# Sixteen heads of probabilities, turnings in 64-row halves and new orders of work in a decoder layer on eight cores

## The chip, the cores and the metric

The kernel runs on the eight cores of one Trainium2 chip. Each core works on four of the 32 batches and none talks to another. The metric is the device time of the slowest core in microseconds (us), median over runs.

## What is computed

One decoder layer in float32 on x and ctx of shape 32 x 256 tokens x 256. It has three parts, each added to its input after a layer norm of that input:

```python
x = x + attn(layernorm(x))            # spectral attention
x = x + xattn(layernorm(x), ctx)      # 16 heads, softmax over 256 keys
x = x + ffn(layernorm(x))             # token-shifted, gated

# attn: q, k, v = unit(x Wq^T + bq), unit(... Wk ...), unit(... Wv ...)   unit: f = fft(.); ifft(f / (|f| + eps))
#       out = unbind(cumsum over tokens(bind(k, v)), q)                   bind: product of spectra; unbind: with the conjugate
# xattn: Q = h Wq + bq; K = ctx Wk + bk; V = K Wv + bv
#        O = Q + softmax(Q K^T / 4) V, per head of width 16
#        O = layernorm(O); O = O + gelu(O Wo + bo); O = layernorm(O)
# ffn: xr, xk = mixes of x and of x one token earlier
#      out = sigmoid(xr Wr^T) * (relu(xk Wk^T)^2 Wv^T)
```

## The kernel before

A batch is two tiles of 128 tokens by 256 columns. Nothing is scheduled at run time: each engine has its own hand-set list of calls, one function per step and batch, and semaphores join the lists. An engine works its list strictly in order, so a call that waits holds all calls behind it. `b` is the batch, 0 to 3.

**The steps of one batch.** `h_norm`, `turn_h` and `h_turned_out` normalise x and turn it (transpose it on TensorE, copy it from PSUM on ScalarE). `spec_kv` and `spec_q` multiply by weights that `fold` has joined with the Fourier matrix. `squares_added`, `log_squares`, `magnitudes`, `log_magnitudes`, `log_kv` and `inverses` make one over the magnitudes; `kv_real`, `kv_imag`, their `_sum` parts, `bind` and `unit` make the products. `cumsum`, `sums_out`, `g_real`, `g_imag` and their sums, `turn_g`, `inverse` and `residual` give x1. Then `h2_norm`, `turn_h2`, `proj_q`, `turn_q`; `proj_k` and `proj_v` work from ctx. `q_out_of`, `k_high`, `k_low`, `q_low` write q and k in a high and a low part, and SyncE's DMAs put the parts into `q_stack` and `k_stack` (`stack_q_hi`, `stack_k_lo` and so on, two to four DMAs each). These stacks have three places (R = 3), so that the stacks of batch 3 wait for the last `exp_scores` of batch 0.

**Attention.** `max_scores(b, j)` makes the scores of two heads, each in 64 rows of the array, for VectorE's `maxima`. GpSimd's `m_parts` cuts the maxima in three, `turn_m` turns them, `stack_m` puts them into the stack; `exp_scores(b, j)` then makes scores less the maximum for ScalarE's `exps`, which writes two heads into `probs`. `probs` holds 8 heads, so `exps(b, j)` waits until `attend` has read the heads of four pairs before. `attend(b, g)` works on four heads in 32 columns each. `values_out`, `turn_o`, `one_over_sums`, `take_heads` and `add_heads` bring the result to `o_sb`.

**The rest.** `o_stats`, `o_moments`, GpSimd's `f_inv_std`, `on_norm`, `turn_on`, `on_out`, `proj_o`, `gelu_out`; `scale_on`, `add_gelu`, `o2_stats`, `centre`, `x2_sum`; `h3_norm`, `turn_h3`, `h3_out`, `difference`, `mix_r`, `mix_k`, `ffn_r`, `ffn_k`, `relu_out`, `k_squared`, `ffn_v`, `tanh_out`, `gate`, `y_sum`, `store_y`. `halve_wv` halves the last weight once, ahead of `ffn_v(0)`. Exponentials and gelu need different tables of ScalarE, so each `gelu_out` among the `exps` costs a load on the way in and one on the way out.

**Banks.** Each PSUM result goes to a bank out of the tables `BANK`, `N_PAIR` and `T_PAIR`, and `take` waits until its last reader has emptied it. Work on 64 rows (`max_scores`, `exp_scores`), on 32 columns (`attend`) and on the full array are three ways of using TensorE; its list changes between them 64 times.

**The start.** `keep_warm(30, 7)` issues 30 matmuls of 256 columns on zeros ahead of `fold(0)`. SyncE loads weights, x and ctx in its list's order; `load_c(2)` waits for `proj_k(0)`.

## Time and profile before

| | us |
|---|---|
| median of 3 runs | 175.56 (173.79 to 175.64) |
| the profiled execution | 175.33 |
| its span on the slowest core (core 4) | 172.6 |
| spans of the cores | 167.8 to 172.6 |
| TensorE, VectorE, ScalarE, GpSimd busy on core 4 | 155.0, 133.9, 111.1, 71.9 |

The span is from the first to the last instruction of a core; the time has some 2.7 us around it. Busy time of TensorE is that of matmuls whose ends are modelled and overlap, so it reads high: what counts is when one starts after another. A time in brackets behind a row of the timeline is how long the engine was idle before it, with the engine that it waited for. The granted clock is a share of 2.4 GHz: 0.5 in a stretch is the lower level, 1.2 GHz.

### The profile page before, as it was taken

What the parts mean: (1) busy time and instruction counts of PE and PEld (TensorE: products, weight loads), DVE (VectorE), ACT (ScalarE), POOL (GpSimd) and SP (SyncE); (2) the same over time, 40 slices, a digit from 0 to 9 for tenths busy, and PEclk for the clock granted to TensorE, in tenths of its full rate; (3) what the DMA queues carried; (4) which work ended last, traced back from release to release, by engine and by line L of the source; (5) the groups of instructions that cost most, each with busy time, mean ns of one, the idle gap of its engine ahead of it and who ended that gap; (6) DMA issues with size and microseconds to landing.
All of it is one profiled execution on the core that took longest, in us unless ns stands there. A gap on an engine that the chain in (4) does not pass through costs nothing.

```text
span 172.6 us, 3241 instructions; the slowest of 8 cores (167.8 to 172.6 us)
## 1 busy us (share of the span) xinstructions
PE 155.0 (90%) x1058; PEld 110.6 (64%) x1058; DVE 133.9 (78%) x323; ACT 111.1 (64%) x170; POOL 71.9 (42%) x140
## 2 busy tenths in 40 slices
PE   7949999999999999799999969999789986799980
PEld 5648576777867767577675645756645664578860
DVE  0587698957498999998889755999796949778743
ACT  2016688995897882758888874998789474652220
POOL 6020602084408898973400417263733153551220
PEclk9969999999999999999999987999969999999997
DMA  4883996202763516006206560000000000000131
GB/s 107 239 265 117 252 331 230 54 7 68 214 180 91 156 33 177 5 10 188 56 28 182 155 164 1 4 2 6 9 0 2 0 0 4 0 2 0 61 122 61
DMA packets 14644, 15.46 MB, mean 90 GB/s; under 512 B 1502, under 2 KB 13086, under 8 KB 14622
## 3 DMA queue, kind: packets, MB, share of 16 engines
q1 hardware_dynamic: 14628, 15.27, 30.6%
q8 instruction: 8, 0.13, 0.3%
q14 instruction: 8, 0.07, 0.2%
HBM read 6.10 MB, written 1.05 MB: 41 GB/s over the span
## 4 chain that ended last, share of the span: by engine, by line
PE 60%; DVE 14%; ACT 8%; issue 7%; DMA 5%; POOL 3%; SPq 2%; ACTq 0%; DVEq 0%; POOLq 0%
PE banks L617 17%; PE banks L775 8%; PE banks L657 8%; DVE neg_max L1433 8%; PE banks L609 7%; PE banks L758 5%; DMA cT<-in_ctx 4%; PE banks L592 4%; PE banks L735 3%; PE banks L822 2%; PE banks L600 2%; POOL unit_q L413 1%; DMA k_stack<-k_parts 1%; ACT probs L1135 1%; PE banks L637 1%
## 5 line engine op out<-in xcount | busy, mean ns | idle before, releaser
L1433 DVE TENSOR_REDUCE neg_max<-banks 128x4 f32<-128x1024 f32 x32 | 37.6, 1214 | 6.3 <-PE banks L735 6.3
L1135 ACT ACTIVATE probs<-banks 128x1024 f32<-128x1024 f32 x32 | 31.3, 1026 | 5.2 <-PE banks L758 3.7
L775 PE MATMUL banks<-probs,v_sb 128*32 128x256 f32 x256 | 19.0, 427 | 0.5 <-ACT probs L1135 0.5
L758 PE MATMUL banks<-q_stack,k_stack 64*128 64x256 f32 x128 | 15.0, 324 | 1.8 <-ACT probs L1135 1.4
L657 PE MATMUL banks<-wf,hT 128*128 128x512 f32 x32 | 15.1, 598 | 0.0
L758 PEld LDWEIGHTS banks<-q_stack,k_stack 64*128 64x128 f32 x128 | 9.8, 192 | 8.2 <-ACT probs L1135 3.5
L735 PE MATMUL banks<-k_stack,q_stack 64*128 64x256 f32 x128 | 13.4, 307 | 1.4 <-DMA k_stack<-k_parts 1.2
L735 PEld LDWEIGHTS banks<-k_stack,q_stack 64*128 64x128 f32 x128 | 9.3, 188 | 5.4 <-issue 2.7
L775 PEld LDWEIGHTS banks<-probs,v_sb 128*32 128x32 f32 x256 | 7.6, 120 | 7.3 <-issue 2.8
L413 POOL TENSOR_TENSOR unit_q<-bound,kv 128x512 f32<-128x512 f32 x4 | 5.3, 1327 | 14.4 <-ACT bound L1165 8.0
L609 PE MATMUL banks<-cT,wk_sb 128*128 128x256 f32 x32 | 9.1, 435 | 2.3 <-DMA cT<-in_ctx 2.3
L1793 POOL TENSOR_TENSOR var_eps<-moments,eps_sb 128x2 f32<-128x2 f32 x8 | 1.6, 204 | 20.9 <-DVE moments L1372 20.9
L1827 POOL TENSOR_TENSOR small<-small,half_neg 128x2 f32<-128x2 f32 x12 | 9.0, 749 | 1.5
L617 PE MATMUL banks<-wvf_sb,qT 128*128 128x256 f32 x32 | 7.8, 386 | 1.9 <-ACT wvf_sb L1191 1.1
L609 PEld LDWEIGHTS banks<-cT,wk_sb 128*128 128x128 f32 x32 | 7.1, 224 | 3.6 <-DMA wk_sb<-in_wk 2.5
L1095 ACT ACTIVATE k_parts<-banks,cols 128x256 fp32r<-128x256 f32 x8 | 3.4, 482 | 8.6 <-PE banks L609 8.6
L617 PE MATMUL banks<-wo_sb,nT 128*128 128x256 f32 x32 | 7.9, 389 | 0.9 <-ACT nT L1159 0.9
L657 PEld LDWEIGHTS banks<-wf,hT 128*128 128x128 f32 x32 | 5.7, 190 | 4.7 <-issue 4.3
L609 PE MATMUL banks<-h2T,wq_sb 128*128 128x256 f32 x32 | 7.8, 387 | 0.6 <-ACT h2T L1091 0.6
L822 PE MATMUL banks<-h,wkf_sb 128*128 128x256 f32 x32 | 7.6, 381 | 0.6 <-DVE h L1558 0.6
L617 PEld LDWEIGHTS banks<-wvf_sb,qT 128*128 128x128 f32 x32 | 5.8, 190 | 3.6 <-issue 2.9
L617 PE MATMUL banks<-idft_sb,gT 128*128 128x256 f32 x32 | 7.7, 384 | 0.1
(179 smaller groups left out, 376.3 us busy)
## 6 DMA issues: line engine op xcount, KB each, us to landing
k_stack<-k_parts SPq DMA_DIRECT2D x24, 128.0 KB, 3.0
q_stack<-q_parts SPq DMA_DIRECT2D x24, 128.0 KB, 2.4
x_sb<-in_x SPq DMA_DIRECT2D x4, 256.0 KB, 5.9
cT<-in_ctx SPq DMA_DIRECT2D x4, 256.0 KB, 4.2
out_rows<-x_sb SPq DMA_DIRECT2D x4, 256.0 KB, 2.1
spec<-in_attn_w SPq DMA_DIRECT2D x3, 256.0 KB, 6.4
...
```

The costliest lines, as they stand in the source:

```text
L413: eng.tensor_tensor(o2[:], gelu[:], scaled[:], ALU.add).then_inc(o2_done, 1)
L592: last = pe.transpose(to[:, c * S + s * P:c * S + (s + 1) * P], source[:, s, c * P:(c + 1) * P], ident)
L609: last = pe.matmul(to[:, m * S:(m + 1) * S], weight[:, c, m * P:(m + 1) * P], right[:, c], start=(m == 0 and c == 0), stop=(c == DC - 1), ...
L617: last = pe.matmul(to[:, s * D:(s + 1) * D], left[:, c, s * P:(s + 1) * P], right[:, c], start=(s == 0 and c == 0), stop=(c == DC - 1), sk ...
L657: last = pe.matmul(to, hT[:, c, s * P:(s + 1) * P], wf[:, c, 0:2].rearrange("p i n -> p (i n)"), start=(c == 0), stop=(c == DC - 1), skip_ ...
L735: last = pe.matmul(to[:, 512 * c + s * S:512 * c + (s + 1) * S], q_stack[here, b % R, j, s * P:(s + 1) * P], k_stack[here, b % R, j], star ...
L758: last = pe.matmul(to[:, 512 * c + s * S:512 * c + (s + 1) * S], k_stack[here, b % R, j, s * P:(s + 1) * P], q_stack[here, b % R, j], star ...
L775: last = pe.matmul(to[2 * DH * j:2 * DH * (j + 1), (g % 2) * S:(g % 2 + 1) * S], v_sb[:, b % R, s, h], probs[:, h % 8, s], start=(s == 0), ...
L822: last = pe.matmul(to[:, m * S:(m + 1) * S], wkf_sb[:, c, m * P:(m + 1) * P], xk[:, c], start=(m == 0 and c == 0), stop=(c == DC - 1), ski ...
L1135: act.activation(probs[:, 2 * (j % 4):2 * (j % 4) + 2].rearrange("p h s n -> p (h s n)"), pairs[T_PAIR[b][j]][:], ACT.Exp, scale=SOFTMAX_S ...
L1433: v.tensor_reduce(neg_max[:, b % R, :, 2 * j:2 * j + 2].rearrange("p s c -> p c s"), pairs[N_PAIR[b][j]][:].rearrange("p (c s n) -> p c s ...
L1827: pool.tensor_tensor(f_rstd[:, n], f_var[:, n], half_neg[:], ALU.pow).then_inc(f_rstd_done[n], 1)
```

## The change

- **Probabilities.** `spec`, `sq`, `mag` and `mag2` are cut from one tile `spectral`. From batch 1 on, the first four pairs of heads go there (`more_probs`), the others to `probs`. Thus `exps` of batches 1 to 3 waits for `attend` eight pairs before, not four.
- **Turnings.** Where a turning's bank number is 8 or more, it is made as two halves of 64 rows into the two banks of a pair. This is so for `turn_m(0)`, `turn_m(2)` and `turn_on(0)` alone. With it and the new order, the list changes between the three ways 51 times.
- **The end.** `ffn_v(3)`, `gate(3)`, `y_sum(3)` and `store_y(3)` are each made in two halves of 128 tokens.
- **No fillers.** `keep_warm(30, 7)` is gone.
- **Orders.** All five lists and the bank tables are new. On VectorE, x's statistics and `h_norm(0)` stand ahead of `row_sums_of(0)`. On SyncE, `load_x(0)` is first, and the later weights (`load_ffn`) and `fill_pad_rows` stand ahead of `load_c(1)`, `stack_k_lo(0)` and `stack_k_hi(0)`.
- **Between engines.** From GpSimd to VectorE: `log_kv(1)`, `kv_real_sum(1)`, `kv_real(2)`, `g_real(1)`, `g_imag_sum(1)`, all of g for batch 2, `add_heads(2, 0)`, `add_gelu(1)`, `add_gelu(2)`. From VectorE to GpSimd: `kv_imag_sum(0)`, `bind(1)`, `g_real_sum(3)`, `q_low(2)`, `add_heads(2, 1)`; `y_sum` 0 against 2. From VectorE to ScalarE: `h2_norm(0)`, `on_out(0)`, `on_norm(2)`, `h3_norm(3)`, `relu_out(1)`, `relu_out(2)`.
- **halve_wv** moves from behind `k_squared(0)` to between the exponentials of batch 2.

The core of the diff; the rest is of the same kind:

```diff
@@ helpers
+        def turned_into(i, n, dt=F32):
+            if i < 8:
+                return bank(i).bitcast(dt)[:, 0:n]
+            return pairs[i - 8][:].bitcast(dt).rearrange("p (h k n) -> p k h n", h=2, n=P // 2)[:, 0:n // P]
...
+        more_probs = cut(spectral[:], 0, 8, ST, S)
...
+        def probs_of(b, j):
+            tile = more_probs if b > 0 and j < 4 else probs
+            return tile[:, 2 * (j % 4):2 * (j % 4) + 2]
...
+        def y_half(eng, b, s):
+            eng.wait_ge(gated_done, b + s + 1)
+            eng.wait_ge(h3_done, b + 1)
+            eng.tensor_tensor(x_sb[:, b, s], gated[:, s], x_sb[:, b, s], ALU.add).then_inc(y_done, 1)
@@ SyncE
+            load_x(0)
             load_aw(0)
             load_dft()
             load_consts()
-            load_x(0)
+            load_c(0)
             load_aw(1)
             load_raw(0)
-            load_c(0)
             load_aw(2)
             load_squares()
             load_x(1)
+            load_x(2)
+            load_x(3)
+            load_raw(1)
+            load_ffn(0)
+            load_ffn(1)
+            fill_pad_rows()
+            load_c(1)
             load_idft()
...
+            load_ffn(2)
+            stack_k_lo(0)
+            load_ffn(3)
+            stack_k_hi(0)
+            load_c(2)
...
-            load_ffn(1)
             stack_m(1)
+            stack_k_hi(3)
             clear_m(3)
-            stack_k_hi(3)
@@ TensorE
+            def turn_block(i, k, block, square):
+                if i < 8:
+                    return pe.transpose(bank(i).bitcast(block.dtype)[:, k * P:(k + 1) * P], block, square)
+                half = P // 2
+                for h in range(2):
+                    here = slice(h * half, (h + 1) * half)
+                    last = pe.transpose(bank(2 * (i - 8) + h).bitcast(block.dtype)[:, k * half:(k + 1) * half], block[here],
+                                        square[here, here])
+                return last
...
+            def ffn_v_half(b, s):
+                to = bank(BANK["ffn_v_half"][s])
+                take((BANK["ffn_v_half"][s],), gated_done, b + s + 1)
...
-            keep_warm(30, 7)
             fold(0)
...
             proj_o(2)
+            ffn_r(0)
+            turn_h3(1)
             ffn_k(0)
-            turn_h3(1)
-            ffn_r(0)
             turn_on(3)
             proj_o(3)
+            ffn_v(0)
             ffn_k(1)
-            ffn_v(0)
+            ffn_r(1)
             turn_h3(2)
             ffn_v(1)
-            ffn_r(1)
             ffn_k(2)
...
-            ffn_v(3)
+            ffn_v_half(3, 0)
+            ffn_v_half(3, 1)
@@ ScalarE, exps
-                need(act, pv_done, (HP * b + j - 4) // 2 + 1)
+                if b == 0:
+                    need(act, pv_done, (j - 4) // 2 + 1)
+                elif b > 1 or j >= 4:
+                    act.wait_ge(pv_done, (HP * (b - 1) + j) // 2 + 1)
...
+            on_norm(2)
             values_out(3, 0)
             values_out(3, 1)
             on_out(2)
             gelu_out(2)
             h3_norm(1)
+            on_norm(3)
             h3_out(1)
-            on_norm(3)
+            tanh_out(0)
             on_out(3)
+            relu_out(0)
+            k_squared(0)
             gelu_out(3)
...
```

## Rows read from the trace of the kernel before

**Rows 1.** The page: span, busy times, and DMA rate in 40 equal slices.

```profile
span 172.6 us, 3241 instructions; the slowest of 8 cores (167.8 to 172.6 us)
PE 155.0 (90%) x1058; PEld 110.6 (64%) x1058; DVE 133.9 (78%) x323; ACT 111.1 (64%) x170; POOL 71.9 (42%) x140
...
GB/s 107 239 265 117 252 331 230 54 7 68 214 180 91 156 33 177 5 10 188 56 28 182 155 164 1 4 2 6 9 0 2 0 0 4 0 2 0 61 122 61
```

**Rows 2.** Span and mean granted clock of core 1.

```profile
core 1: 167.8 us, clock 0.997
```

**Rows 3.** Windows, core 4: length; PE, PEld, DVE, ACT, POOL busy; clock; DMA.

```profile
55.00:98.00 43.00, 41.07 (x361) 28.96 (x360) 39.97 (x60) 31.56 (x51) 24.46 (x44) 1.00 0.35 96
98.00:107.00 9.00, 7.65 (x74) 4.55 (x74) 4.27 (x9) 5.84 (x10) 4.02 (x8) 0.81 0.35 94
107.00:135.00 28.00, 25.91 (x267) 16.80 (x264) 24.70 (x67) 24.37 (x29) 13.58 (x30) 0.94 0.01 4
135.00:168.60 33.60, 28.75 (x136) 22.85 (x134) 24.59 (x68) 14.36 (x25) 11.72 (x21) 1.00 0.07 24
```

**Rows 4.** Source line 626 on core 1: ns minimum, median, maximum; first, last start.

```profile
L626 PE MATMUL banks<-still x30: 273/421/421, 1.0 to 6.8; 128*128 128x256 bf16 x30
```

**Rows 5.** Timeline of TensorE on core 4: start, length, what, idle before.

```profile
10.81 3.40 PE L609 MATMUL banks<-cT,wk_sb 128*128 128x256 f32 x8 [2.32 <-DMA cT<-in_ctx]
...
16.49 3.67 PE L657 MATMUL banks<-wf,hT 128*128 128x512 f32 x8
...
100.48 0.51 PE L735 MATMUL banks<-k_stack,q_stack 64*128 64x256 f32 x4 [1.22 <-DMA k_stack<-k_parts]
...
103.03 3.32 PE L775 MATMUL banks<-probs,v_sb 128*32 128x256 f32 x32
...
140.90 0.63 PE L592 MATMUL banks<-squares_sb,g_cross 128*128 128x128 f32 x4 [0.54 <-ACT g_cross L1146]
...
143.95 0.63 PE L592 MATMUL banks<-squares_sb,on 128*128 128x128 f32 x4 [0.69 <-ACT on L1146]
...
150.27 1.96 PE L617 MATMUL banks<-wvf_sb,qT 128*128 128x256 f32 x8 [1.08 <-ACT wvf_sb L1191]
...
160.47 1.89 PE L617 MATMUL banks<-wvf_sb,qT 128*128 128x256 f32 x8
162.19 1.89 PE L822 MATMUL banks<-h,wkf_sb 128*128 128x256 f32 x8
```

**Rows 6.** Timeline of ScalarE on core 4.

```profile
37.90 0.86 ACT L1095 ACTIVATE k_parts<-banks,cols 128x256 fp32r<-128x256 f32 x2
```

**Rows 7.** Operations by line and shape on core 4: busy us, mean ns.

```profile
L1146 ACT ACTIVATE on<-o_sb,small 128x256 f32<-128x256 f32 x4 | 2.2, 591 | 0.5 <-POOL small L1830 0.5
...
L1159 ACT ACTIVATE nT<-banks,one 128x512 f32<-128x512 f32 x2 | 1.4, 687 | 0.9 <-PE banks L592 0.9
...
L371 DVE TENSOR_TENSOR g_cross<-sums,unit_q 128x256 f32<-128x256 f32 x2 | 0.8, 419 | 0.0
```

**Rows 8.** Timeline of the DMA issues of SyncE on core 4.

```profile
86.23 1.56 SPq L511 DMA_DIRECT2D q_stack<-mT  x2
...
89.76 2.57 SPq L470 DMA_DIRECT2D k_stack<-k_parts  x4
```

**Rows 9.** Timeline of TensorE on core 1: scores, scores, then a full-array product.

```profile
77.88 0.40 PE L735 MATMUL banks<-k_stack,q_stack 64*128 64x256 f32 x4
78.12 0.40 PE L758 MATMUL banks<-q_stack,k_stack 64*128 64x256 f32 x4
78.45 1.13 PE L796 MATMUL banks<-wo_sb,factors 128*128 128x256 f32 x4
```

**Rows 10.** Timeline of GpSimd on core 4: add_gelu(2).

```profile
139.91 1.26 POOL L413 TENSOR_TENSOR unit_q<-bound,kv 128x512 f32<-128x512 f32 x1 [5.37 <-issue]
```

**Rows 11.** Timeline of VectorE on core 4: the last gate.

```profile
168.68 0.69 DVE L1576 SCALAR_TENSOR_TENSOR gated<-x,banks 128x512 f32<-128x512 f32 x1 [2.25 <-PE banks L617]
```

More of the change, by code:

```diff
@@ L45 @@
     "fold": (0, 0, 3),
-    "turn_h": (2, 3, 6, 7),
-    "spec_q": (2, 0, 6, 0),
-    "cumsum": (1, 3, 1, 0),
-    "turn_g": (3, 4, 5, 1),
-    "inverse": (1, 1, 4, 1),
-    "turn_h2": (3, 1, 0, 6),
-    "proj_q": (1, 4, 0, 6),
-    "turn_q": (3, 4, 0, 6),
-    "proj_k": (1, 5, 2, 5),
-    "proj_v": (4, 0, 0, 2),
-    "turn_m": (1, 1, 7, 1),
-    "sum_wo": (0,),
-    "turn_on": (2, 3, 1, 1),
-    "proj_o": (3, 3, 3, 3),
-    "turn_h3": (5, 1, 1, 0),
-    "ffn_k": (0, 1, 1, 7),
-    "ffn_r": (2, 5, 5, 0),
-    "ffn_v": (0, 4, 6, 1),
-    "spec_kv": ((2, 3), (5, 7), (2, 0), (3, 5)),
-    "turn_o": ((7, 6), (7, 3), (1, 3), (2, 0)),
-    "attend": ((1, 7), (7, 2), (2, 0), (4, 0)),
+    "turn_h": (2, 4, 7, 1),
+    "spec_q": (5, 1, 7, 1),
+    "cumsum": (0, 4, 3, 4),
+    "turn_g": (7, 3, 5, 1),
+    "inverse": (3, 1, 1, 1),
+    "turn_h2": (7, 1, 5, 2),
+    "proj_q": (7, 0, 0, 3),
+    "turn_q": (0, 0, 0, 3),
+    "proj_k": (1, 5, 0, 1),
+    "proj_v": (6, 2, 4, 6),
+    "turn_m": (8, 1, 10, 6),
+    "sum_wo": (1,),
+    "turn_on": (8, 0, 0, 1),
+    "proj_o": (0, 0, 7, 2),
+    "turn_h3": (2, 7, 1, 4),
+    "ffn_k": (0, 2, 0, 5),
+    "ffn_r": (6, 0, 5, 6),
+    "ffn_v": (3, 1, 4),
+    "ffn_v_half": (7, 0),
+    "spec_kv": ((0, 4), (2, 3), (4, 2), (1, 3)),
+    "turn_o": ((2, 3), (2, 0), (1, 0), (1, 6)),
+    "attend": ((0, 2), (2, 3), (1, 7), (3, 2)),
 }
 N_PAIR = (
[4 rows of a table removed]
[4 rows of a table added]
 )
 T_PAIR = (
[4 rows of a table removed]
[4 rows of a table added]
 )
@@ L836, in ffn_v @@
                 full_rows_times(bank(BANK["ffn_v"][b]), k2, wvf_sb, vf_mm)
-            keep_warm(30, 7)
+            def ffn_v_half(b, s):
+                to = bank(BANK["ffn_v_half"][s])
+                take((BANK["ffn_v_half"][s],), gated_done, b + s + 1)
+                if s == 0:
+                    pe.wait_ge(k2_done, b + 1)
+                for c in range(DC):
+                    last = pe.matmul(to[:, 0:D], k2[:, c, s * P:(s + 1) * P], wvf_sb[:, c], start=(c == 0), stop=(c == DC - 1),
+                                     skip_group_check=True)
+                last.then_inc(vf_mm, 1)
             fold(0)
@@ L1276, in _ @@
             exps(1, 4)
-            values_out(1, 0)
             exps(1, 5)
@@ L1286, in _ @@
             exps(2, 1)
+            q_rows_out(3)
             exps(2, 2)
+            on_out(0)
             exps(2, 3)
+            gelu_out(0)
+            halve_wv()
             exps(2, 4)
-            gelu_out(0)
             exps(2, 5)
             exps(2, 6)
+            m_rows_out(3)
+            values_out(2, 0)
             exps(2, 7)
-            values_out(2, 0)
-            m_rows_out(3)
             gelu_out(1)
@@ L1302, in _ @@
             exps(3, 4)
+            h3_out(0)
             exps(3, 5)
@@ L1311, in _ @@
             h3_norm(1)
+            on_norm(3)
             h3_out(1)
-            on_norm(3)
+            tanh_out(0)
             on_out(3)
+            relu_out(0)
+            k_squared(0)
             gelu_out(3)
-            relu_out(0)
-            tanh_out(0)
-            k_squared(0)
-            halve_wv()
             h3_norm(2)
+            relu_out(1)
+            h3_out(2)
             k_squared(1)
-            h3_out(2)
             tanh_out(1)
+            h3_norm(3)
+            relu_out(2)
             h3_out(3)
@@ L1638, in _ @@
             x1_moments(1)
+            q_low(v, 0)
+            v_out(0)
+            v_out(1)
             k_low(2)
+            g_imag(v, 2)
+            g_real(v, 2)
+            g_imag_sum(v, 2)
+            g_real_sum(v, 2)
+            maxima(0, 0)
             squares_added(3)
-            maxima(0, 0)
             maxima(0, 1)
             maxima(0, 2)
+            v_out(2)
             maxima(0, 3)
-            v_out(2)
-            g_real_sum(v, 2)
             maxima(0, 4)
+            residual(2)
+            x1_stats(2)
+            x1_moments(2)
             maxima(0, 5)
```

448 lines of the change are left out of this document (220 added, 228 removed), and 16 rows, old and new, of tables (N_PAIR, T_PAIR).

## The prediction, made before the changed kernel was run

> **What bounds the kernel now.** I read the page first: TensorE is busy 155.0 of 172.6 us, but its busy time reads high, so the question is where it stands idle and what it waits for [rows 1]. Next the cores: core 1 needs 167.8 us at a clock of 0.997, core 4 172.6 [rows 1, 2]. Then the windows of core 4. The missing clock is 9 x (1 - 0.81) = 1.7 us of full-speed time in 98 to 107 and 28 x 0.06 = 1.7 us in 107 to 135; a third such stretch lies ahead of 14 us [rows 3]. So the 4.8 us between the two cores is mostly time at the lower level. By stage [rows 3]: from 55 to 98 VectorE, which reduces the maxima, is busy 40.0 of 43 us and TensorE 41.1; from 98 to 135 TensorE and ScalarE share the limit (33.6 and 30.2 of 37); from 135 on TensorE is busy 28.8 of 33.6, no other engine more than 25, and TensorE's idle time is the latency of batches 2 and 3. The timeline of TensorE names those waits: 1.22 us for a DMA into k_stack, 0.69 us for `on_norm(3)`, 1.08 us for `halve_wv`; at the start it waits 2.32 us for ctx and then does `proj_k(0)` in 3.40 us at the lower level [rows 5]. One such call takes 162.19 - 160.47 = 1.72 us at full clock.
>
> **The change, step by step**, against the profiled execution's 175.33 us.
>
> *Head, +1.0 (0 to +2.3).* Without fillers TensorE does nothing before `fold(0)`. The fillers themselves ran at the lower level: 421 ns each, against 273 for the last, over 5.8 us [rows 4]. On core 4 this bought nothing, since `proj_k(0)` still ran low. `proj_k(0)` waits for the same bytes as before (ctx and wk change places), so it starts near 10.8 again, low. If the clock is up after it, as on core 4, the cost is nothing. If it stays low until `spec_kv(0, 0)`, the calls between 14.2 and 16.5 take 2.3 us more. I take +1.0, because now there is less work ahead of it than before. `fold(0)` comes later, as x's statistics are ahead of it on VectorE; the 2.32 us wait for ctx hides that, and with that cover gone each further microsecond counts in full. SyncE's earlier load of x(0) costs nothing in the same cover.
> The Trainium skill (TensorE: Matmul & The Clock Gate, What's actually happening) says that the low clock is the resting state and that activity lifts it. The fillers' 421 ns agree. By that rule every core, also those that started at full clock, is low from its first matmul until it has worked for a while: with the head's upper end in place of +1.0 the sum is 173.1, by the rows of core 4 alone 171.8.
>
> *55 to 98 us, +0.5 (-1.9 to +0.9).* VectorE gets g of batch 2: six operations of 0.42 us where it had one, +2.1 us [rows 7]. It loses `g_real_sum(3)` (0.4) and `q_low(2)`, twice as wide (0.8): net +0.9, with 3.0 us idle there. Nothing usable of that idle time is +0.9. The other end is all of TensorE's 1.93 us idle gone, because `residual(2)` now stands ahead of three maxima and g(2) is three times shorter than on GpSimd. VectorE is the fuller engine here, so I stay on the loss side. g(1) adds 1.3 us ahead of 55, where VectorE has some 16 us idle (133.9 less 93.5 in the four windows is 40 of the first 55, the last 1.4 included): nothing; +1.3 without that cover.
>
> *The stall at 100 us and its low clock, -2.6 (0 to -2.9).* Batch 3's stacks fill from the 14 DMAs that SyncE issues behind `stack_m(1)` at 86.2; `stack_k_hi(3)` went out at 89.76 [rows 8]. Now `maxima(1, 7)` stands ahead of `residual(3)` and `turn_m(1)` ahead of `max_scores(2, 0)`, so `stack_m(1)` and its 1.56 us of issue are done before `exp_scores(0, 7)` opens the place. That is more than the 1.22 us stall. `stack_k_hi(3)` ahead of `clear_m(3)` changes only their order. After the stall comes the low stretch (3.32 us for two `attend`), 1.7 us. I take nearly both; the second low stretch, in 107 to 135, I leave.
>
> *98 to 135 us, ScalarE, +0.4 (-1.3 to +2.5).* ScalarE gets `on_norm(2)` 2 x 0.59, `on_out(0)` 0.69 and `halve_wv`, as wide as that, up to 0.69 [rows 7]: +2.5 us on 30.2, with 6.8 idle. The idle time hides it, helped by the wider ring: `exps(3, 4)` no longer waits for `attend(3, 0)`. What is queued behind these calls is the exponentials, and TensorE waits for them. If no idle time can be used it is +2.5; if only the ring counts, as much as the next step's bound is gained.
>
> *Fewer changes of use, -0.4 (-1.3 to 0).* A pair of scores takes 0.24 us between scores and 0.33 ahead of a full product [rows 9]: some 0.1 us a change. 64 become 51: at most -1.3, and only where TensorE sets the pace. The three halved turnings belong here; they are in the 51. Their doubled instructions cost nothing where both halves run side by side, at most one turning more, 3 x 0.4 us, inside the range's upper end.
>
> *From 135 us on, -2.4 (-0.6 to -3.0).* Behind `proj_o(2)`, gelu, with its table, and `h3_norm(1)` set `turn_h3(1)` at 140.9 as before [rows 5]. Then `ffn_k(0)` to 143.1 and `turn_on(3)` at once: `on_norm(3)` no longer stands behind `add_gelu(2)` on GpSimd (1.26 us [rows 10]), so its 0.69 us wait goes. `on_out(3)` follows `tanh_out(0)`, and `proj_o(3)` starts at 144.5, 1.0 earlier. It ends at 146.2; `k_squared(0)` is done by 145.5 and the halving long since, so `ffn_v(0)` goes on at once (1.08 gone), then `ffn_k(1)`, `ffn_r(1)`, `turn_h3(2)` up to 151.8. What is late next: `h3_out(2)` and `k_squared(1)` (0.6 each) hold `ffn_v(1)` until 153.3, 1.4 us of new wait. From there five calls of 1.72 and a turning end at 164, and `ffn_v` of batch 3 waits for `k_squared(3)` until 164.9, ending at 166.7 against 168.5: -1.85. Halving the end takes 0.35 off each of `gate` and `y_sum` (0.69 [rows 11]), less a little: -0.55. The smallest gain is the halves alone. `y_sum(0)` on GpSimd ahead of `difference(3)` (1.3 us) is hidden: `difference(3)` waits for `h3_out(3)`.
>
> Sum: 175.33 + 1.0 + 0.5 - 2.6 + 0.4 - 0.4 - 2.4 = 171.8. The median shown is 0.23 above the profiled execution: **172.0 us**.
>
> **Rivals.** *The gains in the end are paid for in ScalarE's stage.* ScalarE keeps its waits (+2.5 instead of +0.4) and TensorE waits for it, so fewer changes bring nothing (+0.4): 174.5, within 1%. For it: 2.5 us more on an engine that shares the limit. Against it: 6.8 us idle.
> *The middle tightens.* TensorE's idle time from 55 to 98 goes (-1.9 instead of +0.5): 169.6. For it: GpSimd's g(2) and `residual(2)` behind eight maxima are the chain there. Against it: VectorE's 93%.
> *Slower: the first DMAs.* Ahead of the last part of `stack_k_hi(0)` there now stand 7.4 MB (all loads and pads in list order). `k_high(1)` waits for it at the place where it stood near 36 us (37.90 less four copies of 0.5 that it passes [rows 6]), and `spec_kv_out(2, 0)` and all of ScalarE stand behind it. At the mean of the five full slices among the first seven (263 GB/s [rows 1]) it lands at 28 us; at 220, the mean of all seven, at 34. It decides below 206 GB/s. At 180 it lands at 41 us: +5, 177 us.
> *The new orders do not do what they are for, because low-clock stretches come elsewhere*: -2.6 becomes 0: 174.6. Core 1, with none, shows what they are worth.
>
> **How the numbers follow.** Chances: forecast 0.45, tightened middle 0.14, ScalarE's stage 0.18, clock elsewhere 0.11, DMAs (or ScalarE's stage with the head's upper end on top) 0.12. A measurement can tell 1% from no change, 1.8 us: faster is below 173.8, slower above 177.3. The forecast's case is faster in nearly all of its range (a tenth of it lies above 173.8), the middle one too; that makes 0.60. The two near 174.5 and that rest make 0.28, the last 0.12. The forecast's own range is 170.4 to 173.8. The range for 8 in 10 takes in the tightened middle with the end's upper gain and both cases near 174.5 with half of the head's upper bound: **169.2 to 175.9**.
>
> **What would show it.** `spec_kv(0, 0)` starts at 16.5 to 18.8 on every core and the calls ahead of it run low; no wait for k_stack at `max_scores(3, 0)`; VectorE above 95% from 55 to 98; ScalarE above 85% in the stage of `exps(2, 0)` to `values_out(3, 1)`; from the end of `attend(3, 3)` to the last matmul 32.4 us instead of 34.3; a wait of some 1.4 us ahead of `ffn_v(1)` and none ahead of `ffn_v(0)`. The prediction is wrong if ScalarE waits for `k_in` at `k_high(1)`, or if the exponentials of batches 2 and 3 take as long as before while TensorE waits for them.

## The result, and the profile after

| | before | after |
|---|---|---|
| median (us) | 175.22 (173.79 to 175.64, 4 runs) | 168.88 (168.76 to 169.04, 4 runs) |
| the profiled execution | 175.33 | 168.76 |
| its slowest core | core 4, 172.6 | core 7, 166.7 |

The ratio is 0.965 [0.959, 0.971]: faster by 3.5%. I had forecast 172.0 in a range of 169.2 to 175.9, so the direction was right and the size was outside the range, at its fast end. Some executions fall into a slower state of the chip; medians and ranges below hold them, ratios, intervals and counts over runs or core spans do not. The reader is to see where the 3.1 us between 172.0 and 168.88 come from.

The page and the spans of three cores, after (before: [rows 1, 2]):

```profile
span 166.7 us, 3201 instructions; the slowest of 8 cores (164.5 to 166.7 us)
...
PE 145.3 (87%) x1036; PEld 107.0 (64%) x1036; DVE 132.1 (79%) x325; ACT 113.7 (68%) x179; POOL 65.1 (39%) x131
...
core 2: 164.6 us, clock 0.998
...
core 5: 166.1 us, clock 0.990
...
core 7: 166.7 us, clock 0.990
```

The cores now lie within 2.2 us of each other, against 4.8. The windows of core 7, with the columns of [rows 3] (length; PE, PEld, DVE, ACT, POOL busy; clock; DMA):

```profile
55.00:98.00 43.00, 40.68 (x337) 29.74 (x335) 38.78 (x58) 30.59 (x49) 24.64 (x42) 0.96 0.33 92
98.00:107.00 9.00, 8.41 (x122) 5.63 (x122) 7.18 (x17) 8.27 (x13) 2.37 (x8) 1.00 0.14 40
107.00:135.00 28.00, 25.63 (x272) 17.52 (x270) 25.35 (x73) 24.66 (x32) 13.79 (x29) 1.00 0.01 4
135.00:166.70 31.70, 24.87 (x120) 20.70 (x118) 20.91 (x59) 14.88 (x26) 10.90 (x20) 1.00 0.10 34
```

The 0.81 and 0.94 of [rows 3] have become 1.00 and 1.00. One stretch at the lower level is left in these windows on this core, from 71.5 to 75.5 us, behind the 0.96. ScalarE is busy 32.9 of the 37 us from 98 to 135 (89%), where it was busy 30.2.

**By stage, slowest core against slowest core.** The starts of four calls in the timelines of TensorE cut the span:

| stage | core 4 before | core 7 after | difference | forecast |
|---|---|---|---|---|
| to `spec_kv(0, 0)` | 16.49 | 16.63 | +0.14 | +1.0 |
| to the first `max_scores` | 39.40 | 38.87 | -0.53 | 0 |
| to `attend(3, 3)` | 77.37 | 74.79 | -2.58 | -2.1 |
| to `ffn_v(3)` | 33.31 | 31.29 | -2.02 | -1.85 |
| to the end of the span | 6.03 | 5.12 | -0.91 | -0.55 |
| around the span | 2.73 | 2.06 | -0.67 | 0 |
| sum | 175.33 | 168.76 | -6.57 | -3.5 |

The last line but one is no work of the kernel. The profiled execution of before had 2.73 us around its span. Of 28 later runs of the same kernel 22 have 2.05 to 2.16, as after has. My sum started 0.6 us too high.

The third line hides its mechanism, because each slowest core carries its own stretches at the lower level. Core 1 before and cores 2 and 3 after have none in it: 74.2 us against 72.8. These are the shortest of either kernel; over all cores without such a stretch it is 74.2 to 74.9 us before (cores 1, 5, 6, 7) and 72.8 to 74.2 after (cores 0, 2, 3, 4, 6).

### The profile page after: what moved, and what is told of

The parts are those of the page before. It is cut to its first block, busy times and chain, and to the rows that moved or that the text cites. A ratio compares the mean times of both kernels' runs of the same rounds, so it can differ in the third digit from the quotient of the medians.

```text
span 166.7 us, 3201 instructions; the slowest of 8 cores (164.5 to 166.7 us)
## 1 busy us (share of the span) xinstructions
PE 145.3 (87%) x1036; PEld 107.0 (64%) x1036; DVE 132.1 (79%) x325; ACT 113.7 (68%) x179; POOL 65.1 (39%) x131
## 4 chain that ended last, share of the span: by engine, by line
PE 73%; DVE 9%; ACT 7%; issue 5%; DMA 2%; POOL 1%; ACTq 0%; DVEq 0%; POOLq 0%
PE banks L655 18%; PE banks L647 10%; PE banks L695 8%; PE banks L812 7%; PE banks L619 5%; PE banks L773 5%; PE banks L859 4%; PE banks L795 4%; DVE neg_max L1495 3%; PE banks L638 3%; PE banks L675 2%; PE banks L710 2%; DMA x_sb<-in_x 2%; ACT L1221 1%; ACT probs L1191 1%
## 5 line engine op out<-in xcount | busy, mean ns | idle before, releaser
L1191 ACT ACTIVATE probs<-banks 128x1024 f32<-128x1024 f32 x20 | 19.9, 1044 | 1.4 <-PE banks L795 1.4
L795 PE MATMUL banks<-q_stack,k_stack 64*128 64x256 f32 x128 | 13.6, 312 | 1.2 <-ACT spectral L1191 0.6
L675 PE MATMUL banks<-spectral 128*128 128x128 f32 x24 | 4.2, 329 | 9.3 <-DVE spectral L1414 9.3
L1191 ACT ACTIVATE spectral<-banks 128x1024 f32<-128x1024 f32 x12 | 11.7, 1034 | 0.2 <-PE banks L795 0.2
L812 PE MATMUL banks<-probs,v_sb 128*32 128x256 f32 x160 | 10.3, 383 | 0.6 <-ACT probs L1191 0.6
L675 PEld LDWEIGHTS banks<-spectral 128*128 128x128 f32 x24 | 3.9, 234 | 9.3 <-issue 9.3
L647 PE MATMUL banks<-h2T,wq_sb 128*128 128x256 f32 x32 | 9.0, 432 | 0.0
L1893 POOL TENSOR_TENSOR small<-small,eps_sb 128x2 f32<-128x2 f32 x12 | 2.6, 215 | 16.0 <-DVE small L1525 16.0
L1065 ACT ACTIVATE wf<-banks 128x512 f32<-128x512 f32 x3 | 1.8, 598 | 9.6 <-PE banks L675 9.5
L312 DVE TENSOR_SCALAR h_sb<-x_sb,moments,rstd 128x256 f32<-128x256 f32 x8 | 3.9, 526 | 5.3 <-PE banks L619 2.8
```

The lines of the kernel that those rows point to most:

```text
L647: last = pe.matmul(to[:, m * S:(m + 1) * S], weight[:, c, m * P:(m + 1) * P], right[:, c], start=(m == 0 and c == 0), stop=(c == DC - 1), ...
L675: last = pe.matmul(to[:, c * D:(c + 1) * D].rearrange("p (h t k) -> p h t k", h=2, t=2)[:, :, t], aw_parts[:, i, t, c * P:(c + 1) * P], df ...
L795: last = pe.matmul(to[:, 512 * c + s * S:512 * c + (s + 1) * S], k_stack[here, b % R, j, s * P:(s + 1) * P], q_stack[here, b % R, j], star ...
L812: last = pe.matmul(to[2 * DH * j:2 * DH * (j + 1), (g % 2) * S:(g % 2 + 1) * S], v_sb[:, b % R, s, h], probs_of(b, h // 2)[:, h % 2, s], s ...
L1191: act.activation(probs_of(b, j).rearrange("p h s n -> p (h s n)"), pairs[T_PAIR[b][j]][:], ACT.Exp, scale=SOFTMAX_SCALE).then_inc(exp_done, 1)
```

## The experiments

The kernels ran in four groups, each group on one chip beside the kernel before. The chips differ (before: 175.05, 175.13, 176.62 and 175.81), so ratios are what compares; the kernel after stands at 0.965.

### What the low-clock stretches hang on

In before I had seen the stretch in 107 to 135 and left it in. TensorE's timeline of core 3 of the kernel before, and its windows (columns as above), show what comes ahead of it:

```profile
119.21 1.68 PE L600 MATMUL banks<-wv_sb,k_parts 128*128 128x256 f32 x12
120.82 0.98 PE L758 MATMUL banks<-q_stack,k_stack 64*128 64x256 f32 x12
...
123.79 0.50 PE L758 MATMUL banks<-q_stack,k_stack 64*128 64x256 f32 x4 [1.41 <-ACT probs L1135]
...
126.72 1.93 PE L775 MATMUL banks<-probs,v_sb 128*32 128x256 f32 x16
...
122.00:124.00 2.00, 0.59 (x6) 0.36 (x6) 2.00 (x9) 1.99 (x3) 1.19 (x3) 1.00 0.00 0
...
126.00:127.00 1.00, 1.00 (x12) 0.69 (x12) 1.00 (x6) 1.00 (x2) 0.22 (x1) 0.50 0.00 0
127.00:128.00 1.00, 1.00 (x13) 0.39 (x8) 0.97 (x4) 1.00 (x2) 0.86 (x3) 0.50 0.00 0
128.00:129.00 1.00, 1.00 (x12) 0.42 (x6) 0.76 (x3) 0.32 (x1) 0.60 (x2) 0.50 0.00 0
```

`proj_v(3)` (L600) is done before the scores, then TensorE works 0.59 of 2 us, waiting for the exponentials; on this core the clock falls to 1.2 GHz about two microseconds later, and an `attend` of 1.07 us takes 1.93. All eight cores have the wait of 1.40 us; four (0, 2, 3, 4) have the low stretch behind it. After, `proj_v(3)` stands between `exp_scores(3, 1)` and `exp_scores(3, 2)` and fills that hole. Core 7 after:

```profile
120.06 0.74 PE L795 MATMUL banks<-q_stack,k_stack 64*128 64x256 f32 x8
121.14 0.63 PE L823 MATMUL banks<-squares_sb,oT 128*128 128x128 f32 x4 [0.35 <-ACT oT L1197]
121.52 1.65 PE L638 MATMUL banks<-wv_sb,k_parts 128*128 128x256 f32 x12
123.39 0.74 PE L795 MATMUL banks<-q_stack,k_stack 64*128 64x256 f32 x8 [0.21 <-ACT spectral L1191]
```

No core is at the lower level anywhere between 98 and 135 us. The 1.4 us of the wait are as much as separates 74.2 from 72.8, but no run shows that they are all of it: core 1 of before also waited 0.91 us for `k_stack`. Two runs move this call, and with it the short `turn_o(2, 1)`, one in each kernel:

```diff
# e2_after_proj_v_earlier, in the kernel after
+            proj_v(3)
             exp_scores(3, 0)
             exp_scores(3, 1)
-            turn_o(2, 1)
-            proj_v(3)
             exp_scores(3, 2)
+            turn_o(2, 1)
# e1_before_proj_v_later, in the kernel before
-            proj_v(3)
             exp_scores(3, 0)
             exp_scores(3, 1)
+            turn_o(2, 1)
+            proj_v(3)
             exp_scores(3, 2)
-            turn_o(2, 1)
```

> The changed kernel, with proj_v(3) ahead of exp_scores(3, 0) and turn_o(2, 1) behind exp_scores(3, 2), as before. Theory A: ScalarE's start of batch 3 is late by the 1.5 us of proj_v(3), a wait of more than 1 us comes back and with it low stretches on some cores: 168.9 + 1.0 to + 3. Theory B: + 1.5 without low stretches. If the wider ring and the other orders were what removed the stretch: + 0.5 at most, no low stretch.

Measured: 174.23 us (172.79 to 175.45), ratio 1.005 [0.997, 1.014]. The place of `proj_v(3)` and `turn_o(2, 1)` takes the whole gain away. All eight cores show the same two waits, 2.2 and 1.1 us, and 7 to 11 us at the lower level. TensorE on core 5, timeline and windows:

```profile
124.38 0.79 PE L795 MATMUL banks<-q_stack,k_stack 64*128 64x256 f32 x4 [2.22 <-ACT spectral L1191]
125.10 1.12 PE L823 MATMUL banks<-squares_sb,oT 128*128 128x128 f32 x4
127.34 1.94 PE L795 MATMUL banks<-q_stack,k_stack 64*128 64x256 f32 x12 [1.12 <-DVE heads L1511]
...
124.00:127.00 3.00, 1.84 (x8) 1.22 (x8) 0.67 (x3) 2.27 (x3) 0.00 (x0) 0.53 0.00 0
127.00:130.00 3.00, 2.16 (x13) 1.75 (x14) 3.00 (x13) 1.77 (x2) 1.63 (x3) 0.50 0.00 0
```

> The kernel before, with exp_scores(3, 0), exp_scores(3, 1) and turn_o(2, 1) ahead of proj_v(3). In its trace ScalarE started the exponentials of batch 3 late, TensorE waited 1.4 us for them near 122, and a low-clock stretch (0.5 for 3.4 us, 1.7 us of work lost) began 2 us after that on cores 0, 2, 3 and 4. Theory A, such waits bring the stretch: the wait shrinks, no core shows a low stretch between 107 and 135, and the time falls by 1.0 (wait) to 2.7 us (wait and stretch), to 172.5 to 174.2. Theory B, the stretch comes from the load of the cores whatever the order: three or four cores still show it, the time falls by 1.0 at most. Prediction's view (it left this stretch in): as B.

Measured: 175.5 us (174.1 to 178.87), ratio 1.015 [1.001, 1.029]. The stretch at 124 to 129 is gone from all cores, so the place of the calls does set it. But the time is no lower. The wait now stands later, TensorE on core 3:

```profile
126.73 0.50 PE L758 MATMUL banks<-q_stack,k_stack 64*128 64x256 f32 x4 [1.54 <-DVE heads L1449]
```

All eight cores have this wait (1.52 to 1.54 us), another of 0.8 us for `q_stack` 5 us ahead of it, and no low stretch behind either. So a wait as long as that of before does not bring the stretch by itself; what else it takes is open. On three cores (0, 6, 7) a low stretch lies at 99 to 105, behind their wait for `k_stack`. In the old order the hole is moved, not filled; only with the rest of the new order is there work for it.

Both runs bear on a rule of the Trainium skill (TensorE: Matmul & The Clock Gate, section A second HAM failure mode: psum-queue depth-cycling): frequent short idle times between groups of matmuls can be enough to make the clock swing between its two levels. The traces agree in part: ahead of the low stretch of core 3 of before the longest idle time in the rows shown is 1.41 us, but in e1 idle times of 1.5 us on all eight cores brought none.

### The sixteen heads

```diff
# e5_after_eight_heads: the kernel after with one ring of 8 heads
-            tile = more_probs if b > 0 and j < 4 else probs
+            tile = probs
@@ TensorE: attend(1, 0) must now come ahead of exp_scores(1, 5)
@@ exps
+                need(act, pv_done, (HP * b + j - 4) // 2 + 1)
# e15_before_sixteen_heads: the kernel before, with `spectral`, `more_probs`, `probs_of` and the waits of after, nothing else
```

> The changed kernel with the probabilities of 8 heads only (all in probs, each exps waits for attend four pairs before), and attend(1, 0) ahead of exp_scores(1, 5), without which this order would not run through. Theory A, the 16 heads are what lets the new order keep TensorE fed from 90 to 130 us: waits for attend come back, two to four of 0.5 to 1 us, and with them low-clock stretches: 170.5 to 173. Theory B, the prediction's: the ring is worth 0.7 to 1.3 us, 169.6 to 170.2, no low stretch. Theory C: nothing, 168.9 within 0.4.

Measured: 171.54 us (170.64 to 172.62), ratio 0.981 [0.971, 0.991]. Spans with a mean clock of 0.994 or more have a median of 164.6 us in after (25 of 32) and 167.8 in e5 (27 of 32): 3.2 us. Against e6 below, which equals after and ran on e5's chip, it is 2.9 (164.9, 25 of 32). The waits of ScalarE from 98 to 131 us (total, times, longest), of core 0 of e5:

```profile
ACT probs L1183 <- PE banks L812: 3.3, 4, 1.7
```

The exponentials stand waiting for `attend` to read the old heads, and on core 2 of the kernel after no such line is left. With it the stage from `max_scores(0, 0)` to `attend(3, 3)` takes 75.9 to 76.2 us on seven cores instead of 72.8. None of these seven is at the lower level in it: the time came as theory A had it, its low-clock stretches did not.

> The kernel before with nothing but the 16 heads of probabilities (first four pairs of batches 1 to 3 in the spectral tiles). Theory R (the wider ring pays by itself): what it is worth in the kernel after, about 3 us on cores without low clock, comes here too, 172 us. Theory O (it pays only with the order of work that was written for it; in the old order exps(b, j) seldom waits for attend of four pairs before): less than 1 us.

Measured: 176.01 us (174.78 to 180.2) against 175.81, ratio 1.000 [0.995, 1.005]. The wider ring alone is worth nothing. In the order of before the exponentials seldom wait for `attend`; the ring pays by allowing an order in which they run far ahead. So its 3.2 us can't be added to what the order brings: they are one thing.

### The head

```diff
# e3_before_no_fillers
-            keep_warm(30, 7)
# e4_after_with_fillers, e14_after_fillers_5_rounds: after with keep_warm(30, 7) back ahead of fold(0), set_zeros() first on VectorE
# e9_after_with_old_dma_order: after with SyncE's list of loads and stacks of before
# e13_after_again: after, unchanged
```

> The kernel before without keep_warm(30, 7). Prediction's term: proj_k(0) low on all cores, the clock back by about 14 us at best; +1.0 (0 to +2.3) on the time. Rival from the result, where spec_kv(0, 0) starts at 16.5 in the median of the cores against 16.3 with fillers: the cores that had gone low anyway (0, 4, 5, 6) set the end, so +0.0 to +0.3, and cores 1, 2 and 7 are later by 1.5 to 2.

Measured: 173.82 us (172.79 to 174.82), ratio 1.003 [0.996, 1.009]. `spec_kv(0, 0)` starts at 16.9 us (median of the cores) instead of 16.3.

> The changed kernel with the 30 filler matmuls back ahead of fold(0) (they end near 7.2, fold(0) starts at 9.3). Prediction's view: they save what their absence cost, 1.0 us: 167.9. Rival: with 2 us of idle between them and fold(0), and proj_k(0) waiting no longer, about half the cores go low all the same: 168.9 within 0.4, with the start of spec_kv(0, 0) spread from 14.5 to 16.6 over the cores instead of 15.7 to 18.0.

Measured: 169.28 us (167.67 to 184.47), ratio 0.979 [0.964, 0.993], with e1's the widest interval. Seven cores fell to the lower level between 8 and 10 us anyway, for 3.5 us or more. But `spec_kv(0, 0)` started at 15.7 us (median of the cores), not at 16.5, so it stayed open whether fillers gain 0.8 us. Two runs of one group settled it:

> The kernel after, unchanged, beside the next two on the same chip. All theories: 0.965 of the kernel before, 168.9 us, low clock at 71 to 75 us on a quarter of the cores.

> The kernel after with its 30 fillers back, timed against the kernel after of the same call. Theory H (taking the fillers away did cost about 0.9 us at the head, and the new order of loads and of VectorE's first work gave that back): 0.8 to 1.2 us less than the kernel after, first spec_kv(0, 0) near 15.7 us instead of 16.5. Theory N (fillers are worth nothing at the head): the same time within 0.3 us, since the slowest core is set by where low clock falls later.

Measured: 169.04 us (168.34 to 171.74) without fillers and 169.18 (168.28 to 169.59) with them, with ratios of 0.962 [0.957, 0.967] and 0.962 [0.958, 0.966]; `spec_kv(0, 0)` starts at 16.3 and 16.4. Theory N holds for the time: thirty matmuls ahead of the first real one are worth nothing here. They are worth something only to a core whose clock they keep up. One core of eight is such a one in the profiles of e4 and e14 (core 7, `spec_kv(0, 0)` at 14.65 and 14.67 us), four of eight in before (1, 2, 3, 7), and the slowest core is another. TensorE on core 7 of the kernel after shows what I had feared, and that it was small; the last line is from its windows:

```profile
9.30 2.04 PE L675 MATMUL banks<-spectral 128*128 128x128 f32 x8 [9.30 <-DVE spectral L1414]
11.14 3.19 PE L647 MATMUL banks<-cT,wk_sb 128*128 128x256 f32 x8
14.17 1.09 PE L675 MATMUL banks<-spectral 128*128 128x128 f32 x8
...
9.50:14.00 4.50, 4.50 (x16) 3.94 (x17) 3.19 (x13) 0.60 (x1) 0.00 (x0) 1.00 0.97 261
```

`fold(0)` and `proj_k(0)` run low (2.04 us against 1.09 for the same eight matmuls later; `fold(0)` takes 2.04 or 2.05 on all eight cores), and full speed is back from 14.2 on. The clock column reads 1.00 in this stretch all the same: in a kernel without fillers the first low stretch shows in the lengths alone, and the mean clocks of its cores leave it out. The calls between 14.2 and 16.5, at which my upper end of +2.3 was aimed, run at full speed.

> The changed kernel with SyncE's list of before (x(0) fourth, ctx(0) behind wk, ffn weights and pads late). Theory A, the DMA order only feeds the head: x(0) lands 2 to 4 us later, h_norm(0) stands first on VectorE, so fold(0) and all behind it are 2 to 4 us late: 171 to 173. Theory B, it also matters at 100 us: a wait for k_stack ahead of max_scores(3, 0) of 1 us and low-clock stretches there on some cores, on top. Prediction's step: stack_m(1) early enough whatever the order, so no such wait.

Measured: 174.23 us (173.69 to 191.36), ratio 0.987 [0.980, 0.994], against 0.965: about 3.8 us dearer. `spec_kv(0, 0)` starts at 18.7 to 21.6 us. VectorE on core 1 of e9, and its first `fold` on TensorE:

```profile
8.40 0.75 DVE L1425 BATCH_NORM_STATS2 stats<-x_sb 128x6 f32<-128x256 f32 x2 [8.40 <-DMA x_sb<-in_x]
...
13.64 2.04 PE L675 MATMUL banks<-spectral 128*128 128x128 f32 x8 [13.64 <-DVE spectral L1414]
```

In the kernel after the same statistics start at 3.43 us (core 0), as x is loaded first. VectorE's new list, with x ahead of the folding, needs SyncE's new list; with the old one the weights wait for x on VectorE.

### The end

```diff
# e10_after_whole_end: ffn_v(3), gate(3), y_sum(3), store_y(3) whole
# e7_after_y_sum_on_gpsimd
             k_squared(3)
-            y_sum(v, 2)
@@ GpSimd
             difference(pool, 3)
+            y_sum(pool, 2)
# e11_after_halve_wv_late: halve_wv() behind k_squared(0), not between the exponentials of batch 2
# e8_after_tail_swaps
             ffn_r(0)
-            turn_h3(1)
             ffn_k(0)
+            turn_h3(1)
@@ ScalarE
-            h3_out(2)
             k_squared(1)
+            h3_out(2)
# e12_after_more_swaps: e8, and the high part of q written ahead of qT in q_out_of
```

From `attend(3, 3)` on, TensorE of core 7 of the kernel after does what the prediction's working said, wait by wait:

```profile
130.29 1.07 PE L812 MATMUL banks<-probs,v_sb 128*32 128x256 f32 x16 [0.58 <-ACT probs L1191]
...
137.95 0.63 PE L619 MATMUL banks<-squares_sb,g_cross 128*128 128x128 f32 x4 [1.37 <-ACT g_cross L1202]
...
140.14 0.60 PE L619 MATMUL banks<-squares_sb,on 128*128 128x128 f32 x4
141.67 1.97 PE L655 MATMUL banks<-wo_sb,nT 128*128 128x256 f32 x8 [0.93 <-ACT nT L1215]
143.47 1.89 PE L655 MATMUL banks<-wvf_sb,qT 128*128 128x256 f32 x8
...
150.63 1.97 PE L655 MATMUL banks<-wvf_sb,qT 128*128 128x256 f32 x8 [1.38 <-ACT qT L1243]
...
161.58 1.97 PE L881 MATMUL banks<-wvf_sb,qT 128*128 128x256 f32 x8
```

`turn_on(3)` (140.14) has no wait, `ffn_v(0)` (143.47) has none, and `ffn_v(1)` has the new one, 1.38 us.

> The changed kernel with ffn_v(3), gate(3), y_sum(3) and store_y(3) as whole batches. Prediction's term for the halves: 0.55 us, so 169.4. Rival: the trace shows the first half's gate 1.2 us after the matmuls start and the last store shorter by some 0.2 us as well: up to +0.9, 169.8.

Measured: 171.9 us (171.33 to 188.21), ratio 0.974 [0.967, 0.980]. Of this the end itself is about 0.9 us: from the start of `ffn_v(3)` to the end of the span e10 takes 6.0 to 6.5 us on its cores, the kernel after 5.1 to 5.3. The two last operations of VectorE, core 7 of e10 and core 7 of the kernel after:

```profile
161.55 0.69 DVE L1636 SCALAR_TENSOR_TENSOR gated<-x,banks 128x512 f32<-128x512 f32 x1 [1.66 <-PE banks L654]
162.27 0.69 DVE L445 TENSOR_TENSOR x_sb<-gated,x_sb 128x512 f32<-128x512 f32 x1
```

```profile
163.68 0.42 DVE L1646 SCALAR_TENSOR_TENSOR gated<-x,banks 128x256 f32<-128x256 f32 x1
164.14 0.42 DVE L451 TENSOR_TENSOR x_sb<-gated,x_sb 128x256 f32<-128x256 f32 x1
```

From the start of `ffn_v(3)` (159.44 and 161.58) to the end of VectorE it is 3.52 against 2.98 us, the 0.55 of the prediction. From there to the end of the span it is 2.84 against 2.14 on these two cores, and 2.54 against 2.19 in the median of all cores: with the store of half the batch the end is about 0.35 us shorter, a term I did not have. Of the rest of e10's ratio some 0.2 us lie around its span (2.3 us, in after 2.1). What is left I put down to waits that its edit does not touch, which is not shown: four of its eight cores waited 1.1 to 2.2 us for `k_stack` near 100 us, as one core of the kernel after does. TensorE, core 2 of e10 and core 0 of the kernel after:

```profile
102.56 0.74 PE L772 MATMUL banks<-k_stack,q_stack 64*128 64x256 f32 x8 [2.22 <-DMA k_stack<-k_parts]
```

```profile
99.93 0.74 PE L773 MATMUL banks<-k_stack,q_stack 64*128 64x256 f32 x8 [1.21 <-DMA k_stack<-k_parts]
```

> The changed kernel with y_sum(2) on GpSimd at the end of its list, as before the change (y_sum(0) stays on GpSimd). Before, k_squared(3) on VectorE took 1.54 us beside y_sum(2) on GpSimd, and 0.69 after the change. Theory A, the two slow each other: k_squared(3) takes 1.2 to 1.6 us again, the wait ahead of ffn_v(3) comes back as 0.5 to 0.8 us, 169.4 to 169.7. Theory B, the prediction's reading (k_squared costs 1.5 us by its shape): 0.7 us here too, and the time stays at 168.9 within 0.2.

Measured: 169.33 us (168.9 to 169.71), ratio 0.968 [0.962, 0.974]: within the interval of after. It shows what the move of `y_sum(2)` to VectorE avoids. GpSimd and VectorE on core 7 of e7, then the two calls in the kernel before (core 4) and `k_squared(3)` alone in the kernel after (core 7):

```profile
159.60 1.27 POOL L445 TENSOR_TENSOR x_sb<-gated,x_sb 128x512 f32<-128x512 f32 x1 [3.06 <-DVE gated L1638]
160.57 0.85 DVE L1579 TENSOR_TENSOR qT<-cT 128x512 f32<-128x512 f32 x1 [1.05 <-ACT cT L1238]
```

```profile
164.60 1.27 POOL L427 TENSOR_TENSOR x_sb<-gated,x_sb 128x512 f32<-128x512 f32 x1 [3.78 <-DVE gated L1576]
164.88 1.54 DVE L1517 TENSOR_TENSOR qT<-cT 128x512 f32<-128x512 f32 x1 [0.35 <-ACT cT L1182]
```

```profile
160.74 0.69 DVE L1579 TENSOR_TENSOR qT<-cT 128x512 f32<-128x512 f32 x1 [1.05 <-ACT cT L1238]
```

In both kernels with the overlap VectorE's operation ends 0.55 us after GpSimd's: 165.87 to 166.42 before, 160.87 to 161.42 in e7. The second is no constant slowing of VectorE: the overlap is longer before, and so is the operation. The Trainium skill (SBUF — State Buffer, section SBUF: two separate sides) says that GpSimd and a VectorE operation with two inputs from SBUF lock a shared pair of ports, and that the later one is blocked until the first has ended. The traces agree: GpSimd started first in both, and VectorE's operation, 0.69 us alone, ended 0.55 us after GpSimd's in both. For before it meant 1.54 instead of 0.69 us ahead of the last `ffn_v`, 0.85 us on its way; in e7 only the last 0.3 us of GpSimd's operation overlap.

> The changed kernel with halve_wv behind k_squared(0) again. Theory A: before, ffn_v(0) waited 1.08 us for it; here relu_out(0) and k_squared(0) end at 142.7 and ffn_v(0) starts at 143.5, so 0.64 us more is hidden ahead of it, and gelu_out(3) at 143.7 just fits too: 168.9 within 0.3, the gain at ffn_v(0) came from the order and not from the halving. Theory B, the prediction's: the earlier halving is what takes the wait away: +0.5 to +1.1. Either way ScalarE has 0.6 us less in the exponentials of batch 2: up to -0.6.

Measured: 169.18 us (168.74 to 170.17), ratio 0.960 [0.953, 0.967]. From `attend(3, 3)` to `ffn_v(3)` all eight cores take 31.28 to 31.30 us, as after. `halve_wv` costs nothing in either place: with the new order it is done by 140.8 us on core 5, before `ffn_v(0)` starts at 141.02.

> The changed kernel with two swaps: ffn_k(0) ahead of turn_h3(1) on TensorE, k_squared(1) ahead of h3_out(2) on ScalarE. By the timeline the 1.37 us wait ahead of turn_h3(1) is then filled by ffn_k(0), turn_on(3) comes at 139.0 instead of 140.1 and proj_o(3) 1.0 earlier, and the 1.38 us wait ahead of ffn_v(1) shrinks to 0.3, with ffn_k(2) then waiting for mix_k(2). Theory A (the latency of batch 3 sets the tail): -0.8 to -1.5, 167.4 to 168.1. Theory B (what is won is lost again at difference and mix of batches 2 and 3): within 0.4 of 168.9.

Measured: 169.71 us (168.89 to 170.36), ratio 0.970 [0.963, 0.977]. The same stretch takes 31.9 us instead of 31.3. TensorE on core 0 of e8 shows waits that were not there:

```profile
142.45 1.97 PE L859 MATMUL banks<-h,wkf_sb 128*128 128x256 f32 x8 [0.87 <-DVE h L1620]
...
147.94 1.99 PE L655 MATMUL banks<-wvf_sb,qT 128*128 128x256 f32 x8 [0.97 <-ACT h3T L1232]
```

The 1.37 us wait ahead of `turn_h3(1)` is gone, `proj_o(3)` comes 1.0 us sooner after `proj_o(2)`, and then `ffn_k(1)` waits for a `mix_k` that is late because `turn_h3(1)` is.

> The changed kernel with the two swaps of the tail and, in q_out_of, the high part of q ahead of qT, so that the stack DMAs of q go out 0.7 us earlier (max_scores(1, 0) waits 1.3 us for them near 68, and cores 1, 5 and 7 go low at 71). Theory A, that wait brings the low stretch: it is 0.7 us shorter, fewer cores go low at 71, -0.7 to -2 beyond e8. Theory B: q_low is later by the same 0.7 us and its two DMAs land last, so no change beyond e8, within 0.3.

Measured: 170.79 us (170.61 to 171.41), ratio 0.968 [0.962, 0.974]. The high part of q earlier does not help either. Its waits near 69 us are at most 1.1 us and one core goes low there; in e8 they are up to 1.6 us and three cores do. Eight cores each are too few to call that an effect.

### The halved turnings

```diff
# e6_after_full_turnings
-    "turn_m": (8, 1, 10, 6),
+    "turn_m": (0, 1, 4, 6),
-    "turn_on": (8, 0, 0, 1),
+    "turn_on": (0, 0, 0, 1),
```

> The changed kernel with turn_m(0), turn_m(2) and turn_on(0) as turnings of the full array, in one bank of the same pair. Six more changes of use at most, 0.1 us each: up to +0.6 where TensorE sets the pace, by the prediction +0.2: 169.1. Rival: a low-clock stretch near 72 us on all cores, since turn_m(0) lies in the sparse place there: +1. Other rival: nothing.

Measured: 168.74 us (167.93 to 169.31), ratio 0.964 [0.957, 0.972], against 0.965. The halved turnings are worth nothing outside the interval of 0.7%. Of the fewer changes of use they are the part that was tried; the rest of them is bound up with the order.

No version of it beat the kernel after: e4, e6, e7, e8, e11, e12 and e14 are equal to it within their intervals, though in e8 and e12 the stretch behind `attend(3, 3)` is 0.65 us longer on all cores; e2, e5, e9 and e10 are slower.

## Why the prediction was wrong in size

By the table, of the 3.1 us that were missing, the head makes 0.9, the time around the span 0.7, and the stages 16 to 55, 55 to 135 and 135 to the end 0.5 each.

**The base (0.6 us).** I took the profiled execution's own 2.73 us around its span for a property of the kernel. Most other runs of it have 2.1.

**Head, +1.0 forecast, +0.14 measured.** The step that failed is "now there is less work ahead of it than before", from which I took a late rise of the clock. On core 4 of before the clock was up after `proj_k(0)`, fillers or not [rows 5]; I had priced that case at nothing and then did not take it. It is what came, and e13 and e14 show the fillers worth nothing. The sum that the prediction gives "by the rows of core 4 alone", 171.8, still has the +1.0 in it; with nothing for the head it is 170.8.

**16 to 55 us, 0 forecast, -0.53 measured** (-0.4 between cores of either kernel at full clock). No run takes this stage apart; it stays open.

**55 to 135 us, -2.1 forecast, -2.58 measured, made of other parts than I said.**
- *55 to 98.* VectorE did not go above 95%: 38.8 of 43 us on core 7, 40.1 on core 2. TensorE now waits 0.5 to 1.6 us near 69, ahead of `max_scores(1, 0)`, and three of eight cores (1, 5, 7) drop to the lower level at 71 to 75. Those three take 74.6 to 74.8 us for the stage, cores 2 and 3 take 72.8. On core 7:

```profile
69.79 0.50 PE L773 MATMUL banks<-k_stack,q_stack 64*128 64x256 f32 x4 [1.31 <-issue]
...
72.63 3.25 PE L647 MATMUL banks<-h2T,wq_sb 128*128 128x256 f32 x8
```

- *The stall at 100 us, the second step that failed.* All eight cores of before waited for `k_stack` (0.6 to 1.6 us), one of eight after (1.21 us), but not for the reason that I gave. `stack_k_hi(3)` does go out earlier: 31.0 to 33.1 us behind the first `max_scores`, against 33.9. The last pair of DMAs, `stack_k_lo(3)`, does not: 39.8 to 41.7 us behind it, against 40.3 to 40.5. What differs is how long SyncE takes to issue that pair: 1.5 to 2.65 us in before, longer on each core where the wait is longer, and 1.2 us on all cores after. SyncE on core 4 of before, then on core 7 of after:

```profile
96.32 2.32 SPq L470 DMA_DIRECT2D k_stack<-k_parts  x2
...
97.00 1.17 SPq L494 DMA_DIRECT2D k_stack<-k_parts  x2
```

In e3 the pair takes 1.2 us as well, with the lists of before and no fillers, and only one core waits there (0.15 us); with SyncE's old list in the kernel after (e9) it takes 1.2 us too, and two cores wait (0.3 and 0.7 us). Why is open. The length of the issue is not all of it either: core 5 of e1 waits 0.78 us with an issue of 1.16. Nor was the stall worth its length in the kernel before: e3's cores without a low stretch still take 73.9 to 74.5 us for the stage, as core 1 of before with a 0.91 us stall (74.19).
- *The second low stretch.* "The second low stretch, in 107 to 135, I leave" is the step that failed most. The diff moves `proj_v(3)` behind two `exp_scores`, I had the wait in the trace of four cores and not in my rows, and did not ask what the new order does to it. By the rows, filling the hole is worth up to 1.4 us on every core and 1.7 more where the clock fell; e2 shows that putting `proj_v(3)` and `turn_o(2, 1)` back costs 5 to 7 us (174.23 against 168.88 on another chip; 0.040 by the ratios). That the stage came out within 0.5 us of the forecast is luck in part: the new stretch at 71 to 75, some 2 us, stands against this gain.
- *ScalarE and the ring.* ScalarE's extra work was hidden, as said (89% busy; waits of TensorE for it of 0.2 to 0.6 us), and e11 shows `halve_wv` free. But I gave the ring "as much as the next step's bound", 1.3 us at most; e5 puts it at 3.2 on cores at full clock, since the new order rests on it.
- *Fewer changes of use, -0.4.* Not shown; the three halved turnings bring nothing.

**From 135 us on, -2.4 forecast, -2.93 measured.** Up to `ffn_v(1)` every wait came as I named it (1.37, 0.93, none, 1.38 us). The 0.9 us that I had ahead of `ffn_v(3)` did not come, and -1.85 became -2.02. The halves were mis-sized: VectorE's 0.55 was right and the shorter end behind it (0.35 in the median of the cores of e10) was missing. The length of `k_squared(3)`, 1.54 us before and 0.69 after, is part of the wait ahead of `ffn_v(3)` (0.76 us before, none after); the sum has no term for the overlap that ends with `y_sum(2)` on VectorE.

**Of the rivals,** the fast one (169.6) was nearest, by another mechanism: the middle got shorter through the later stage, not through TensorE's idle time from 55 to 98, which is 2.3 us where it was 1.9. Low stretches did come elsewhere (71 to 75), but on three cores, one each. The slow first DMAs did not come: on cores 3 and 7 of the kernel after ScalarE waits for no DMA from 20 to 55 us. The chances, too, do not add up as written: 0.9 of 0.45 and the middle's 0.14 make 0.55 for faster, not 0.60.

**How much is clock.** In the last group, of the kernel before 15 of 104 core spans had a mean clock of 0.994 or more, and their median was 168.4 us; of the kernel after 32 of 40, median 165.2. That is 3.2 us of shorter work, and it is a lower bound. The 165.2 us hold the slow head that the clock column leaves out, while in the kernel before a low head is recorded and takes a core out of the 15. The head's price shows in the first group: the kernel before without fillers (e3) has 169.8 us (40 of 64 spans) against 168.0 with them (19 of 48). With fillers in the kernel after, too (e14), the few cores at full clock have a median of 163.0 (7 of 48), 5.4 us below the 168.4. The slowest core went from 173.4 to 166.9 us on average, 6.5 us; the 3.3 beyond the 3.2 are low-clock stretches and waits that now strike fewer cores. On eight cores the slowest sets the time, so a stretch that strikes half the cores is paid in nearly every run.
